# Triangle attention and triangle multiplication on one core: x loaded from one queue, pair bias spread by SP and POOL, weight work moved behind the variance, second normalisation in halves

**Profiler page.** One profiled execution on the slowest core, in us unless ns is written; L12 is line 12 of the kernel. 1 busy time (PEld: TensorE's weight loads), 2 busy tenths in 40 slices (PEclk: granted clock), 3 DMA queues, 4 the chain that ended last, 5 costly groups with the idle time before them and its releaser, 6 DMA issues.

```text
span 279.4 us, 7233 instructions
## 1 busy us (share of the span) xinstructions
PE 237.3 (85%) x2580; PEld 195.4 (70%) x2580; DVE 210.9 (75%) x368; ACT 208.3 (75%) x953; POOL 144.1 (52%) x132
## 2 busy tenths in 40 slices
PE   7569793769999989999999999999979999587930
PEld 7459530757788878788877878888758866386930
DVE  4025892437999989999999989998755849959790
ACT  0374744369999989999999999999846755569490
POOL 1620000008777667777677777675600029998082
PEclk9957959598999999999999999999999999965695
DMA  9300013653444464436453554440000000000028
GB/s 153 50 3 2 1 28 102 205 191 132 159 167 166 167 216 159 159 134 207 164 202 116 174 175 167 149 147 2 2 2 0 0 2 4 0 4 0 0 42 129
DMA packets 42455, 27.12 MB, mean 97 GB/s; under 512 B 24468, under 2 KB 42420, under 8 KB 42420
## 3 DMA queue, kind: packets, MB, share of 16 engines
q1 hardware_dynamic: 31564, 25.22, 27.6%
q10 hardware_dynamic: 10856, 1.45, 3.3%
HBM read 1.36 MB, written 1.18 MB: 9 GB/s over the span
## 4 chain that ended last, share of the span: by engine, by line
PE 41%; ACT 17%; DVE 13%; SPq 8%; issue 7%; ACTq 5%; DMA 5%; POOL 2%; POOLq 1%; DVEq 0%
ACT maps L667 11%; PE psum L1197 5%; SPq L434 5%; DMA u_st<-u_split 5%; PE psum L1074 4%; PE psum L1161 3%; PE psum L1006 3%; PE psum L1208 3%; PE psum L1164 2%; PE psum L1162 2%; PE psum L1139 2%; PE psum L1096 2%; PE psum L1267 2%; DVE shared L987 2%; SPq L413 2%
## 5 line engine op out<-in xcount | busy, mean ns | idle before, releaser
L667 ACT ACTIVATE maps<-psum,neg_max 96x96 f32<-96x96 f32 x384 | 123.6, 353 | 7.8 <-DVE neg_max L925 5.8
L493 POOL TENSOR_TENSOR maps<-maps,rden 96x768 f32<-96x768 f32 x48 | 70.4, 1467 | 79.2 <-DVE rden L935 72.8
L667 ACT ACTIVATION_READ_ACCUMULATOR maps<-psum,neg_max 96x1 f32 x384 | 83.9, 220 | 0.0
L941 DVE COPY turned<-psum 96x1024 f32<-96x1024 f32 x48 | 58.5, 1219 | 8.0 <-PE psum L1197 7.9
L925 DVE TENSOR_REDUCE neg_max<-psum 96x8 f32<-96x768 f32 x48 | 45.8, 954 | 8.8 <-PE psum L1164 8.5
L1197 PE MATMUL psum<-ident,maps 96*96 96x96 f32 x384 | 40.1, 247 | 0.0
L1161 PE MATMUL psum<-u_st,x_stack 128*96 128x384 f32 x96 | 36.6, 382 | 3.3 <-ACT maps L667 2.2
L1162 PE MATMUL psum<-bias_hi,ident_r 128*96 128x384 f32 x96 | 32.8, 341 | 0.0
L1164 PE MATMUL psum<-bias_lo,ident_r 128*96 128x384 f32 x96 | 32.7, 341 | 0.0
L1197 PEld LDWEIGHTS psum<-ident,maps 96*96 96x96 f32 x384 | 32.1, 126 | 0.0
L1208 PE MATMUL psum<-turned 128*32 128x96 f32 x768 | 25.8, 252 | 0.8 <-DVE turned L941 0.8
(11 more groups left out here) (179 smaller groups left out, 423.7 us busy)
## 6 DMA issues: line engine op xcount, KB each, us to landing
u_st<-u_split SPq DMA_DIRECT2D x96, 192.0 KB
x_stack<-shared SPq DMA_DIRECT2D x40, 96.0 KB, 2.0
maps<-in_x ACTq DMA_DIRECT2D x4, 144.0 KB, 4.6
maps<-in_x SPq DMA_DIRECT2D x4, 144.0 KB, 4.0
x_stack<-shared SPq DMA_DIRECT2D x4, 144.0 KB, 2.1
out_y<-maps SPq DMA_DIRECT2D x6, 96.0 KB, 3.1
out_y<-maps ACTq DMA_DIRECT2D x6, 96.0 KB, 3.4
bias_lo<-gate_sb SPq DMA_DIRECT2D x24, 12.0 KB
```

The lines of the kernel that those rows point to most:

```text
L493: pool.tensor_tensor(at, at, rden[:, rows, :].unsqueeze(3).to_broadcast([N, 2, H, N]), ALU.mult).then_inc(probs_ready, 1)
L667: e = act.activation(probs[:, k % SLOTS, n, h], bank_s[r % 4][0:N, h * N:(h + 1) * N], ACT.Exp, bias=neg_max[:, r % BODY, h:h + 1], accum_ ...
L941: dve.tensor_copy(turned[0:N, j % 2].rearrange("p r x -> p (r x)"), psum[0:N, 2 * BANK:4 * BANK]).then_inc(t_ready, 1)
```

**Timings so far.**

| What | us |
|---|---|
| median of three executions | 281.68 |
| the profiled execution | 281.32 |
| its span in the trace | 279.4 |
| PE busy | 237.3 (85%) |
| DVE busy | 210.9 (75%) |
| ACT busy | 208.3 (75%) |
| POOL busy | 144.1 (52%) |

**Reference program.**

```python
x = x + attention(gn(x))         # block 1
x = x + multiplication(gn(x))    # block 2

def gn(v):                       # one mean and variance per channel, over all 9216 tokens
    return (v - mean(v, tokens)) / sqrt(var(v, tokens) + 1e-5)

# attention: xn = layernorm over the 32 channels, gamma, beta; 4 heads of 32
tri_bias = einsum('bijc,hc->bhij', xn, w_bias)
scores = einsum('biqhd,bikhd->bihqk', q, k) + tri_bias[:, None] + mask_bias
o = einsum('bihqk,bikhd->biqhd', softmax(scores), v) * sigmoid(xn @ wg + bg)
out = o @ wo + bo

# multiplication: zn = layernorm over channels; a, b = mask * sigmoid(.) * (.)
out = sigmoid(zn @ g_w + g_b) * (layernorm(einsum('bikh,bjkh->bijh', a, b)) @ z_w + z_b)
```

**Modification.** The eight transfers of x are all issued by SP; ACT issues its thirteen small loads at once. The last three transposes of `first_weights` become `more_weights` and stand behind the variance product; `second_weights` stands behind the centred product. On ACT the copies of the weights stand behind the Sqrt of the variance, and the four `tri_z` copies behind the squares. On DVE the first split of `x_t` stands after the fourth of the six multiplications. The bias is spread by two transfers from SP and two from POOL. In block 2 the quads are normalised in two halves of three, the second half of the centred product lies one bank further, and `project(0)` waits for the first half alone. The numbers of idle products change, and some stand in new places.

```diff
@@ -269 +269 @@
-        bias_spread = sem("bias_spread")
+        bias_spread = [sem(f"bias_spread{n}") for n in range(2)]
@@ -330,0 +331,15 @@
+        PART_AFTER = 3
+        def parts(layer):
+            return (range(QUADS // 2), range(QUADS // 2, QUADS)) if layer else (range(QUADS),)
+        def d_bank(q, layer):
+            return q + 1 if layer and q >= QUADS // 2 else q
+        TURN_BANKS = (3, 7, 3, 7, 4, 7)
+        def turn_bank(q, layer):
+            return TURN_BANKS[q] if layer else 6 + q % 2
@@ -340,3 +355,3 @@
-        IDLE = (40, 6, 8, 9, 28, 3, 6)
-        IDLE_BANKS = (2, 6, 0)
-        IDLE_FIRST = (8, 10, 20, 36)
+        IDLE = (32, 6, 8, 9, 2, 3, 6, 10)
+        IDLE_BANKS = (2, 3, 0)
+        IDLE_FIRST = (12, 3, 24, 22, 8, 20, 4)
@@ -372,0 +388,6 @@
+        def spread_bias(eng, n):
+            eng.wait_ge(bias_copied, QUADS)
+            for h in range(n * H // 2, (n + 1) * H // 2):
+                eng.dma_start(pair_bias[:, h, :], bias_t[h * GROUP:(h + 1) * GROUP]).then_inc(bias_spread[n], 16)
@@ -386,8 +406,0 @@
-        def load_x(eng, members_of_group):
-            for half in range(2):
-                at = slice(half * BLOCKS // 2, (half + 1) * BLOCKS // 2)
-                for f in members_of_group:
-                    eng.dma_start(xt[:, at, f, :],
-                                  x[0, f * BLOCKS:(f + 1) * BLOCKS][at].rearrange("b j c -> j b c")).then_inc(x_loaded[half], 16)
@@ -399 +412,5 @@
-            load_x(sp, (0, 1))
+            for half in range(2):
+                at = slice(half * BLOCKS // 2, (half + 1) * BLOCKS // 2)
+                for f in range(GROUP):
+                    sp.dma_start(xt[:, at, f, :],
+                                 x[0, f * BLOCKS:(f + 1) * BLOCKS][at].rearrange("b j c -> j b c")).then_inc(x_loaded[half], 16)
@@ -430,0 +448,2 @@
+                if not g:
+                    spread_bias(sp, 0)
@@ -504,0 +524 @@
+            spread_bias(pool, 1)
@@ -540 +559,0 @@
-            load_x(act, (2, 3))
@@ -579,2 +597,0 @@
-                if not layer:
-                    first_copies()
@@ -583,0 +601,2 @@
+                if not layer:
+                    first_copies()
@@ -587,0 +607,2 @@
+                    if layer and q == QUADS // 2 + 1:
+                        token_root(parts(1)[0], 4)
@@ -590,3 +611,4 @@
-                                   banks[q][0:N, :], ACT.Square).then_inc(d_squared, 1)
-                    if not layer and q < GROUP:
-                        second_diagonals(q)
+                                   banks[d_bank(q, layer)][0:N, :], ACT.Square).then_inc(d_squared, 1)
+                if not layer:
+                    for f in range(GROUP):
+                        second_diagonals(f)
@@ -597,2 +619,15 @@
-                act.wait_ge(var_ready, 2 * layer + 2)
-                act.activation(tok[:, 2], tok[:, 1], ACT.Sqrt).then_inc(root_ready, 1)
+                    for q in parts(1)[0]:
+                        zn_copy(q)
+                token_root(parts(layer)[-1], 3 * layer + 2)
+            def token_root(quads, count):
+                at = slice(4 * quads[0], 4 * quads[-1] + 4)
+                act.wait_ge(var_ready, count)
+                act.activation(tok[:, 2, at], tok[:, 1, at], ACT.Sqrt).then_inc(root_ready, 1)
+            def zn_copy(q):
+                act.wait_ge(transposed, QUADS + q + 1)
+                act.activation(zn_t[:, 4 * q:4 * q + 4, :].rearrange("p b j -> p (b j)"), banks[turn_bank(q, 1)][:, 0:GN],
+                               ACT.Identity, scale=w_all[:, PW:PW + 1], bias=w_all[:, PW + 1:PW + 2]).then_inc(zn_ready, 1)
@@ -650,4 +684,0 @@
-            act.wait_ge(bias_copied, QUADS)
-            for h in range(H):
-                act.dma_start(pair_bias[:, h, :], bias_t[h * GROUP:(h + 1) * GROUP]).then_inc(bias_spread, 16)
@@ -698,7 +729 @@
-            def zn_copy(q):
-                act.wait_ge(transposed, QUADS + q + 1)
-                act.activation(zn_t[:, 4 * q:4 * q + 4, :].rearrange("p b j -> p (b j)"), banks[6 + q % 2][:, 0:GN],
-                               ACT.Identity, scale=w_all[:, PW:PW + 1], bias=w_all[:, PW + 1:PW + 2]).then_inc(zn_ready, 1)
-            for q in range(QUADS):
+            for q in parts(1)[1]:
@@ -726 +751 @@
-            act.wait_ge(var_ready, 5)
+            act.wait_ge(var_ready, 6)
@@ -806,17 +831,21 @@
-                for q in range(QUADS):
-                    at = slice(4 * q, 4 * q + 4)
-                    dve.wait_ge(d_squared, QUADS * layer + q + 1)
-                    ins = dve.tensor_reduce(tok[:, 0, at], work[:, at], AX.X, ALU.add)
-                link(ins)
-                inverse_root(2 * layer + 1)
-                for q in range(QUADS):
-                    at = slice(4 * q, 4 * q + 4)
-                    to = square[:, at] if layer else by_blocks(square)[:, at].rearrange("j b c f -> j b f c")
-                    dve.tensor_tensor(to, banks[q][0:N, :].rearrange("j (b f c) -> j b f c", c=C, f=GROUP),
-                                      tok[:, 3, at].unsqueeze(3).to_broadcast([N, 4, GROUP, C]), ALU.mult).then_inc(normed, 1)
-            def inverse_root(before):
-                dve.tensor_scalar(tok[:, 1], tok[:, 0], 1.0 / C, EPS, ALU.mult, ALU.add).then_inc(var_ready, 1)
-                dve.wait_ge(root_ready, before + 1)
-                link(dve.reciprocal(tok[:, 3], tok[:, 2]))
+                for part, quads in enumerate(parts(layer)):
+                    for q in quads:
+                        at = slice(4 * q, 4 * q + 4)
+                        dve.wait_ge(d_squared, QUADS * layer + q + 1)
+                        ins = dve.tensor_reduce(tok[:, 0, at], work[:, at], AX.X, ALU.add)
+                    link(ins)
+                    inverse_root(quads, 2 * layer + 2 + part)
+                    for q in quads:
+                        at = slice(4 * q, 4 * q + 4)
+                        to = square[:, at] if layer else by_blocks(square)[:, at].rearrange("j b c f -> j b f c")
+                        dve.tensor_tensor(to, banks[d_bank(q, layer)][0:N, :].rearrange("j (b f c) -> j b f c", c=C, f=GROUP),
+                                          tok[:, 3, at].unsqueeze(3).to_broadcast([N, 4, GROUP, C]), ALU.mult).then_inc(normed, 1)
+                        if not layer and q == PART_AFTER:
+                            part_input(0)
+            def inverse_root(quads, count):
+                at = slice(4 * quads[0], 4 * quads[-1] + 4)
+                dve.tensor_scalar(tok[:, 1, at], tok[:, 0, at], 1.0 / C, EPS, ALU.mult, ALU.add).then_inc(var_ready, 1)
+                dve.wait_ge(root_ready, count)
+                link(dve.reciprocal(tok[:, 3, at], tok[:, 2, at]))
@@ -879 +908 @@
-                dve.wait_ge(root_ready, 5)
+                dve.wait_ge(root_ready, 6)
@@ -884,2 +913,2 @@
-            norm_front(0)
-            for b in range(QUADS):
+            def part_input(b):
@@ -891,0 +921,4 @@
+            norm_front(0)
+            for b in range(1, QUADS):
+                part_input(b)
@@ -907 +940,2 @@
-            dve.wait_ge(bias_spread, 16 * H)
+            for n in range(2):
+                dve.wait_ge(bias_spread[n], 16 * H // 2)
@@ -1041,0 +1076,2 @@
+                        if 2 * q == QUADS:
+                            idle_products(7, IDLE_FIRST[5])
@@ -1064 +1100 @@
-                    second_weights()
+                    more_weights()
@@ -1071 +1107 @@
-                    if layer and q in (res_bank(n) for n in range(RES_EARLY, QUADS)):
+                    if layer and q == QUADS // 2:
@@ -1074 +1110 @@
-                        mm = pe.matmul(banks[q][0:N, n * HD:(n + 1) * HD], centered_t[:, 4 * q + n, :],
+                        mm = pe.matmul(banks[d_bank(q, layer)][0:N, n * HD:(n + 1) * HD], centered_t[:, 4 * q + n, :],
@@ -1088,0 +1125,9 @@
+                if layer:
+                    last = [n for n in range(q) if turn_bank(n, 1) == turn_bank(q, 1)]
+                    need(pe, read, last[-1] + 1 if last else 0)
+                    if q == QUADS // 2:
+                        idle_products(turn_bank(q, 1), IDLE[7])
+                    if q == 1:
+                        pe.wait_ge(z_prep_copied, 1)
+                else:
+                    need(pe, read, q - 1)
@@ -1090,3 +1134,0 @@
-                need(pe, read, q - 1)
-                if layer and q == 1:
-                    pe.wait_ge(z_prep_copied, 1)
@@ -1096 +1138 @@
-                    mm = pe.transpose(banks[6 + q % 2][:, n * N:(n + 1) * N], src, ident[0:N, 0:N])
+                    mm = pe.transpose(banks[turn_bank(q, layer)][:, n * N:(n + 1) * N], src, ident[0:N, 0:N])
@@ -1098 +1140 @@
-                if layer and q < QUADS - 1:
+                if layer and q < QUADS // 2 - 1:
@@ -1109,0 +1152,2 @@
+            def more_weights():
@@ -1122,0 +1167,2 @@
+            second_weights()
+            idle_products(6, IDLE_FIRST[2])
@@ -1127 +1173 @@
-            idle_products(6, IDLE_FIRST[2])
```

(16 more changed lines are left out.)

**Forecast.** Nearly all gain was placed ahead of the first scores, where engines take turns, and around the second normalisation; ACT paces the unchanged attention. Terms of -13.6 to `minus_max` and -0.2 gave -13.8, forecast 268.0 us, range 264.8 to 272.5.

**Outcome.** Change in run time: -3.8%.

| | us |
|---|---|
| before, median of four executions on this chip (range) | 281.81 (279.98 to 282.27) |
| after, median of four (range) | 270.66 (268.40 to 272.41) |
| ratio, 95% interval | 0.962 (0.957 to 0.967) |
| the profiled execution of after, its span | 271.38, 269.5 |

What follows compares the result with a forecast made beforehand.

Steps and rivals of the forecast that it cites:

- Start to mean, -3.5: Kernel start to mean product: ACT without x issues, x in at 9.3, mean product at 12.6 for 16.10 us.
- Mean to centred product, -2.5: Mean product to centred product's start: weight products -0.8, statistics products -0.4, fewer idle products -1.3; start at 17.0 us.
- Centred product at full clock, -0.6: First normalisation's centred product: 5.5 us wholly at full clock, for 6.07 with its first part at half clock.
- the clock does not stay up: Rival: PE's clock falls at the start, weights, centred product and bias stage; costs 5 to 8 us, near 274; chance 0.08.
- Bias stage, -2.6: First multiplication to last bias copy: clock kept up and new engine order end it at 10.1 us for 12.73.
- ACT's issues gone, -3.4, and DVE late, +1.0: After the last bias copy: `high_part` follows at once, 3.4 us won; DVE, still splitting, takes the low part 1.0 late.
- Staging lands near 17: Before first scores: SP's staging transfers, issued 12.1 to 15.6 us after the first multiplication, land near 17.
- Idle products in front of the scores, -1.6: Before first scores: 22 idle products for 36 no longer hold them; copies end at 18.0, 1.6 us won.
- POOL's transfers: Spread bias: POOL's pair in at 14.2, hidden; rival has them late, at 17 or 20, giving 271 us, chance 0.09.
- Attention 0, halves -0.2: Attention unchanged, paced by ACT: 0; second normalisation in halves: -0.2 us, between -1.5 and +1, as `project(1)` paces it.
- signs of being wrong: Idle products ending before copies, DVE idle before the spread-bias split, attention over 149 us, or 1.2 GHz in bias stage.
- late loads: Rival at the start: one queue is slow, x in at 12.6; price 2.3 to 3.5 us, 271 us; chance 0.13.

Runs made afterwards that it cites:

- (c): The changed kernel with all four bias transfers issued by ACT ahead of the first `high_part`, as in the kernel before: 272.28 us, ratio 0.966.
- (b): The changed kernel with SP's two bias transfers issued by ACT behind `wo_t` instead, POOL keeping its two: 270.97 us, ratio 0.962.

**Why the prediction held, and where it was off.**

- *Start to mean, -3.5.* Measured -3.68 (12.42 for 16.10), and 3.5 us when x goes back to two queues. x was in at about 10.0 where I had 9.3; the issue of eight transfers took 6.58 us, which I had not counted, and the twenty idle products hid it but for 0.16 us. My cap of a share of 1 for one queue does not hold exactly (1.12 and 1.01 where SP's queue moved x almost alone), but the rate there, 169 and 155 GB/s, is near my 157, and below the 216 of two queues. The rule of the Trainium skill that I had set against it (DMA: Bandwidth & Descriptors, Issuing engines are not separate DMA queues) says that the rate is not the queue's. Taken without issue time it gave 7.2 to 8.3, which was too early; SP's issue lasted until 7.33, and no run tells a limit of the queue from the pace of its issue.
- *Mean to centred product, -2.5.* Measured 4.41 us for 6.93: -2.52. The order of the three transposes and of ACT's copies had no part in it; how much is the clock, and how much the fewer idle products and the moved `second_weights`, no run separates.
- *Centred product at full clock, -0.6.* This term failed: 7.15 us for the 5.5 forecast, +1.65. I assumed the clock from the table of idle products and did not look at PE's pauses around the variance product (0.95 us ahead of it while ACT squares, and 0.32 ahead of the centred product). The size was right (5.48) as soon as they were filled. It was the rival "the clock does not stay up", in one of the stages that I had priced in it.
- *Bias stage, -2.6.* Last bias copy 10.08 after the first multiplication, forecast 10.1.
- *ACT's issues gone, -3.4, and DVE late, +1.0.* `high_part` begins 9.98 after the first multiplication, the first low part 1.34 behind it, where it was 0.52: 0.8 late. The round trips end at 15.16, forecast 15.6. That 15.6 was itself a slip: by my terms (20.96 before, -2.6, -3.4, +1.0) it is 15.96, and the trips were faster than that, since from the first low part to the third they took 3.28 us for 3.78 at a better clock.
- *Staging lands near 17.* This is the second term that failed. I took SP's issue at 12.1 to 15.6 and let it land 1.4 us later. It was issued from 12.77 to 15.97, and the first score product began at 19.68, 3.71 behind the last issue. In before, the idle products hid this: the kernel with fewer of them has 2.2 us from the last issue (51.87) to the first score product (54.06), already more than I took. Against 17.4, where the first score would have had to be for my `minus_max`, this is +2.3.
- *Idle products in front of the scores, -1.6.* Confirmed in before itself (-1.78). But in the profiled execution of after the clock falls at 41 to 42 us, while they run, and is not back when the scores begin: these take 2.24 us for 1.30, +0.9. Four other kernels made from after have 1.29 to 1.33, so this +0.9 belongs to the execution as much as to the change.
- *POOL's transfers.* The bias was 0.87 us late. POOL's two land 2.7 and 3.7 us after issue, so at about 41.6; the cast begins at 42.72, so SP's two, issued until 39.42, were the last. The rival had the right price and the wrong queue.
- *Attention 0, halves -0.2.* Measured -0.9 and -0.35. In before the early attention ran at 1.2 GHz too (a granted clock of 0.50 from 62 to 65 us), so there was something to gain that I had put at 0.

Sum: `minus_max` at 48.61 for 43.9, which is +1.5 (of the centred product's 1.65, start 0.17 early) +2.3 +0.9. Less the 0.9 of the attention and 0.15 of the halves that is 267.5 + 4.7 - 1.05 = 271.2, and the profiled execution took 271.38. One more error stands in the sum: my terms up to `minus_max` add up to -13.2, not -13.6, and 0.4 is no rounding. With -13.2 the forecast is `minus_max` at 44.4, 267.9 for a profiled execution and 268.3 from the median, and 0.5 of the 2.3 put down to the staging is this slip. Of my signs of being wrong one did appear: DVE stood idle for 0.87 us ahead of the split of the spread bias. That the result still fell in the range is in part luck: the range was opened for late loads and a late bias, and what came late was the staging and the clock, against 0.9 us of attention that I had not counted on.

**What to carry to other kernels.**

Cover every pause of TensorE ahead of a long matmul stage, also the one in which another engine works on data that it has just made: nine idle products ahead of the variance and three more behind it made the next stage 1.7 us shorter, and the stage began no later, since the engine waited anyway. A large step on the critical path (here 3.4 us of issues taken from ACT) gives only what the next late thing leaves; work out the landing time of the transfer that comes next, not just its issue. Keep transfers from a few partitions away from a deadline: they moved at 33 to 56 GB/s, and the wide transfer issued behind them landed the later, the more of them stood in its queue (2.29, 3.46 and 3.71 us for none, one and two, in one trace each).

**What I had not expected of the hardware.**

- While the four bias transfers of 36 KB were under way, 33 to 56 GB/s moved at a share near 0.28; the staging reaches 327 GB/s.
- A wide transfer's end can hang on very little: 1.5 us at a share of 0.06, what one of sixteen DMA engines would show, after the bulk was in.
- Issue time is not fixed: the same four staging issues took 2.50 us behind ACT's bias transfers in (c) and 3.50 us behind them in before, 3.20 us behind SP's own in after, and 5.24 us beside those of ACT and POOL in (b), the last two ending at the same point (15.97 and 15.94 after the first multiplication). What stretches them was not tried.
